# Only the first four sequences of x loaded before the first stage; scratch pads zeroed in the quantised feed-forward

### What does this kernel compute?

```python
# layer 0: self-attention with top-32, cross-attention with rotary positions, ternary feed-forward
x = layernorm(x + L0_attn(x))            # q, k, v = x@W.T + b; top 32 scores of each row; softmax; @Wo.T + bo
x = layernorm(x + L0_xattn(x, ctx, ctx))
x = layernorm(x + L0_ffn(x))             # activations quantised to 8 bits, weights to -1, 0, 1
# layer 1: causal self-attention, cross-attention with relative positions, binary feed-forward
x = layernorm(x + L1_attn(x))
x = layernorm(x + L1_xattn(x, ctx))      # text, image and audio parts of the context have their own keys
x = layernorm(x + L1_ffn(x))
```

### What was edited?

`start` loads x for the first four sequences alone, as its first transfer, and the weights behind it. The other three groups of four sequences are loaded by `sparse_attention`, behind the `keyed` weights, each with a semaphore on which TensorE and GpSimd wait before their first use of the group. The zeros and the six transfers that write the padding move from `start` to `ffn_quantised`.

```diff
+X_GROUP = 4
 # sparse_attention
+        x_loaded = [None] + [buf.sem(f"x_loaded{i}") for i in range(1, B // X_GROUP)]
 ...
-            load_group(1)
+            for i in range(1, B // X_GROUP):
+                these = slice(i * X_GROUP, (i + 1) * X_GROUP)
+                sp.dma_start(x[:, these, :], a["x"][these].rearrange("b s e -> s b e")).then_inc(x_loaded[i], 16)
+                if i == 1:
+                    load_group(1)
             for to, source in prefetch:
 ...
             def turn_x(b):
+                if b >= X_GROUP and b % X_GROUP == 0:
+                    pe.wait_ge(x_loaded[b // X_GROUP], 16)
 ...
                 # add_bias, GpSimd
+                if b >= X_GROUP and b % X_GROUP == 0:
+                    pool.wait_ge(x_loaded[b // X_GROUP], 16)
                 nc.gpsimd.tensor_tensor(x_bias[:], x[:, b, :], b_o[:], ALU.add).then_inc(x_bias_ready, 1)
 # ffn_quantised
+        zeros, pads_ready, pads_out = buf.sb("zeros", [S, H * TEXT]), buf.sem("pads_ready"), buf.sem("pads_out")
+        @block.sync
+        def _(sp):
+            sp.wait_ge(pads_ready, 1)
+            for i in range(4):
+                row = store["spread"].shape[2] * store["spread"].shape[3]
+                sp.dma_start(store["spread"][i].rearrange("s h n -> s (h n)"), zeros[:, 0:row]).then_inc(pads_out, 16)
+            for i in range(2):
+                wide = store["rel"].shape[3] - S - MAXREL + 1
+                sp.dma_start(store["rel"][i, :, :, S + MAXREL - 1:], zeros[:, 0:H * wide].rearrange(
+                    "p (h n) -> p h n", h=H)).then_inc(pads_out, 16)
+            sp.wait_ge(pads_out, 16 * 6)
 ...
             scale_diagonal(0)
             scale_diagonal(1)
+            nc.gpsimd.memset(zeros[:], 0.0).then_inc(pads_ready, 1)
 # start
-            for to, a in loads + [(shared["x"][:], x.rearrange("b s e -> s b e"))]:
+            first = (shared["x"][:, 0:X_GROUP, :], x[0:X_GROUP].rearrange("b s e -> s b e"))
+            for to, a in [first] + loads:
                 sp.dma_start(to, a).then_inc(loaded, 16)
-            sp.wait_ge(pads_ready, 1)
-            for i in range(4):
-                ...
-            for i in range(2):
-                ...
             sp.wait_ge(loaded, 16 * (len(loads) + 1))
-            sp.wait_ge(pads_out, 16 * 6)
 ...
-            nc.gpsimd.memset(zeros[:], 0.0).then_inc(pads_ready, 1)
```

More of the change, by code:

```diff
@@ L1691, in ffn_quantised_weights, with ffn_quantised @@
     return w, loads
-def ffn_quantised(nc, shared, name, weights):
+def ffn_quantised(nc, shared, name, weights, store):
     x, ident = shared["x"], shared["ident"]
@@ L2706, in _, with start @@
             staggered(pool, body)
-def start(nc, shared, x, loads, store):
+def start(nc, shared, x, loads):
     with ExitStack() as ctx:
@@ L2713, in start @@
         loaded, zeroed, ident_ready = buf.sem("loaded"), buf.sem("zeroed"), buf.sem("ident_ready")
-        zeros, pads_ready, pads_out = buf.sb("zeros", [S, H * TEXT]), buf.sem("pads_ready"), buf.sem("pads_out")
         block = ctx.enter_context(nc.Block())
@@ L2718, in _ @@
         def _(sp):
-            for to, a in loads + [(shared["x"][:], x.rearrange("b s e -> s b e"))]:
+            first = (shared["x"][:, 0:X_GROUP, :], x[0:X_GROUP].rearrange("b s e -> s b e"))
+            for to, a in [first] + loads:
                 sp.dma_start(to, a).then_inc(loaded, 16)
-            sp.wait_ge(pads_ready, 1)
-            for i in range(4):
-                row = store["spread"].shape[2] * store["spread"].shape[3]
-                sp.dma_start(store["spread"][i].rearrange("s h n -> s (h n)"), zeros[:, 0:row]).then_inc(pads_out, 16)
-            for i in range(2):
-                wide = store["rel"].shape[3] - S - MAXREL + 1
-                sp.dma_start(store["rel"][i, :, :, S + MAXREL - 1:], zeros[:, 0:H * wide].rearrange(
-                    "p (h n) -> p h n", h=H)).then_inc(pads_out, 16)
             sp.wait_ge(loaded, 16 * (len(loads) + 1))
-            sp.wait_ge(pads_out, 16 * 6)
         @block.gpsimd
         def _(pool):
-            nc.gpsimd.memset(zeros[:], 0.0).then_inc(pads_ready, 1)
             nc.gpsimd.memset(shared["ident"][:], 0.0).then_inc(zeroed, 1)
@@ L2775, in build @@
                     keyed, keyed_loads = relative_context_weights(Buffers(nc, one, "ctxp", semaphores), a)
-                    start(nc, shared, a["x"], first_loads, store)
+                    start(nc, shared, a["x"], first_loads)
                     start_anew(nc, semaphores)
@@ L2786, in build @@
                 start_anew(nc, semaphores)
-                ffn_quantised(nc, shared, "l0ff", quantised)
+                ffn_quantised(nc, shared, "l0ff", quantised, store)
                 start_anew(nc, semaphores)
```

### Where does the old version spend its time?

One profiled execution on the slowest core, in us unless ns is written; L12 is line 12 of the kernel. 1 busy time (PEld: TensorE's weight loads), 2 busy tenths in 40 slices (PEclk: granted clock), 3 DMA queues, 4 the chain that ended last, 5 costly groups with the idle time before them and its releaser, 6 DMA issues. The chain is left out here.

```text
span 1924.6 us, 48598 instructions
## 1 busy us (share of the span) xinstructions
PE 1699.2 (88%) x16548; PEld 1275.2 (66%) x16548; DVE 1310.4 (68%) x4860; ACT 1000.7 (52%) x3354; POOL 765.4 (40%) x1377
## 2 busy tenths in 40 slices
PE   2999999999868988985999799669999999998698
PEld 2666666666435655653999577547777777776687
DVE  1999999999344555554788577457777777777322
ACT  1666666666413443445333355367676767674343
POOL 1334444444311111110111465257777777775122
PEclk9999999999879999997999899879999999999899
DMA  8723424323324222210000000266666666662200
GB/s 216 248 105 110 136 95 148 106 89 127 128 66 133 69 68 71 68 36 2 2 1 2 1 2 2 59 140 174 166 170 170 171 169 168 169 171 67 95 18 18
DMA packets 215883, 190.20 MB, mean 99 GB/s; under 512 B 148452, under 2 KB 190260, under 8 KB 215636
## 3 DMA queue, kind: packets, MB, share of 16 engines
q1 hardware_dynamic: 192916, 136.08, 25.7%
q10 hardware_dynamic: 22720, 51.00, 9.2%
HBM read 94.42 MB, written 76.28 MB: 89 GB/s over the span
## 5 line engine op out<-in xcount | busy, mean ns | idle before, releaser
L2483 POOL TENSOR_SCALAR l1xa_probs<-l1xa_probs,l1xa_inverse,l1xa_gain 112x282 f32<-112x282 f32 (+2 forms) x768 | 347.3, 471 | 160.3 <-DVE l1xa_inverse L2410 160.3
L1588 DVE TENSOR_REDUCE l0xa_less_old<-l0xa_ps_r 112x2 f32<-112x750 f32 x128 | 114.3, 936 | 115.8 <-PE l0xa_ps_r L1408 115.6
L2337 ACT ACTIVATE l1xa_probs<-l1xa_ps_s,l1xa_neg_max 112x282 f32<-112x282 f32 (+1 forms) x512 | 191.7, 386 | 0.0
L1078 DVE MATCH_REPLACE8 l0sa_left<-l0sa_top,l0sa_left 128x112 f32<-128x112 f32 x672 | 167.0, 259 | 0.7 <-issue 0.5
L1134 POOL TENSOR_TENSOR l0sa_probs<-l0sa_kept,l0sa_exps 128x448 f32<-128x448 f32 x64 | 65.1, 1018 | 256.1 <-issue 188.0
L2417 DVE COPY l1xa_probsT<-l1xa_ps_r 128x448 f32<-128x448 f32 x256 | 143.3, 616 | 19.6 <-PE l1xa_ps_r L2222 17.1
L2337 ACT ACTIVATE l1xa_probs<-l1xa_text,l1xa_neg_max 112x77 f32<-112x77 f32 x256 | 93.3, 364 | 116.7 <-DVE l1xa_neg_max L2402 116.7
L2222 PE MATMUL l1xa_ps_r<-all_ident,l1xa_probs 112*96 112x112 f32 (+2 forms) x1024 | 134.3, 277 | 14.6 <-DVE l1xa_probsT L2417 7.1
L1076 DVE MAX8 l0sa_top<-l0sa_left 128x8 f32<-128x112 f32 x672 | 136.3, 262 | 0.3
L888 PE MATMUL l0sa_ps_r<-l0sa_audio,ctxp_w_k_audio 128*128 128x282 f32 x512 | 136.4, 405 | 0.2
L896 PE MATMUL l0sa_ps_r<-ctxp_w_v_audio,l0sa_audio 128*126 128x512 f32 (+1 forms) x288 | 135.7, 599 | 0.4
(11 more groups left out here) (270 smaller groups left out, 3995.9 us busy)
## 6 DMA issues: line engine op xcount, KB each, us to landing
scratch_k<-l0sa_keys SPq DMA_DIRECT2D x32, 750.0 KB, 4.1
l1xa_kT<-scratch_k ACTq DMA_DIRECT2D x64, 375.0 KB, 4.7
scratch_v_audio<-l0sa_values SPq DMA_DIRECT2D x32, 504.0 KB
scratch_rel<-l1xa_rel SPq DMA_DIRECT2D x32, 444.5 KB, 6.7
l1xa_v<-scratch_v_audio ACTq DMA_DIRECT2D x32, 384.0 KB
l1xa_skew<-scratch_rel SPq DMA_DIRECT2D x32, 269.5 KB, 3.4
scratch_spread<-l1xa_probs SPq DMA_DIRECT2D x64, 134.8 KB, 5.7
l0xa_context<-in_ctxT SPq DMA_DIRECT2D x16, 375.0 KB, 3.7
```

The lines of the kernel that those rows point to most:

```text
L1078: ins = nc.vector.match_replace(left[:, n % 2, i, :], top8[:, n % 2, i, r, :], source[:, i, :], TAKEN)
L1588: nc.vector.tensor_reduce(less_old[:, b % 2, first:first + NQ + 1:NQ], banks(("query", n, half))[:S, :, 0:CTX], AX_X, ALU.max, negate=True ...
L2337: last = nc.scalar.activation(probs[:, n % PROBS, h, to:end], sources[j], ACT.Exp, bias=neg_max[:, n % 2, j, h:h + 1], accum_out=total[:, ...
L2483: last = nc.gpsimd.tensor_scalar(at, at, inverse[:, n % 2, j, h:h + 1], gain[:, j:j + 1], ALU.mult, ALU.mult)
```

### How long did it take before?

| what | value |
|---|---|
| median of 3 runs | 1926.92 us (1925.13 to 1930.23) |
| the profiled execution's own time | 1926.43 us |
| its span | 1924.6 us |
| TensorE busy | 1699.2 us (88%) |
| VectorE busy | 1310.4 us (68%) |
| ScalarE busy | 1000.7 us (52%) |
| GpSimd busy | 765.4 us (40%) |
| bytes moved by DMA | 190.20 MB |

### What happened to the run time?

The edit saved 0.68% of the run time.

| | before | after |
|---|---|---|
| median of 7 runs | 1926.92 us (1925.13 to 1931.4) | 1915.82 us (1912.15 to 1920.08) |
| ratio, 95% interval | | 0.9932 (0.9916 to 0.9948) |
| the profiled execution's own time | 1926.43 us | 1915.82 us |
| its span | 1924.6 us | 1914.0 us |

By the ratio the kernel is 0.68% faster, that is 13.1 us of 1926.92 us (interval 10.0 to 16.2 us). The medians in the table differ by 11.1 us, which lies in this interval.

A forecast was written before the change was run, and what follows sets the result against it. The prediction took DMA alone to bound the first 29 us. Starting the first stage 19.3 us earlier, with later stages following rigidly, gave 1926.9 - 19.3 = 1907.6 us, range 1904.0 to 1912.0 us.

The forecast's parts named there:

- the start stage is bound by DMA and would end at 10.0 us: Start stage: DMA alone bounds the first 29 us; last load lands at 8.7 us, first stage starts 19.3 us earlier.
- the other bound: Start stage: if the last load takes 6.4 us to land, the first stage starts at 12.9 us, a gain of 16.4 us.
- off the path: First stage: the late x groups, 1344 KB or about 4 us of DMA, queue behind weights needed sooner and delay nothing.
- 0 to 1 us would pay for both additions: Late x loads in the first stage plus padding writes and memset in the quantised feed-forward: together 0 to 1 us.
- later stages follow rigidly: All stages after the start: they shift earlier by the same 19.3 us, giving 1907.6 us.
- The rival by TensorE's clock: Stretches like 890 to 920 us, granted 0.60, lose 12 us each; two more give 1931.6 us; no chance of its own.

### Why was the prediction wrong?

The forecast was 1907.6 us, a gain of 19.3 us; measured were 1915.82 us, by the ratio a gain of 13.1 us (10.0 to 16.2 us).

The main cause of the outcome: the first stage starts 19.25 us earlier, and 6.9 us of that are lost again some 50 us into it, because the 1344 KB of x that now load there delay SyncE's first store of computed values. That store is issued 46.65 us into the stage instead of 39.75 us. The first stage also computes the values of layer 1's cross-attention and keeps them in an SBUF buffer of three slots until SyncE stores them; when all three are full, ScalarE waits 6.1 us for the first store to land, TensorE waits 4.1 us for ScalarE, and then works for 5 us at a granted clock of 0.58. The kernel with the x loads moved behind those stores took 1906.77 us (ratio 0.9907, interval 0.9888 to 0.9926) and had no such wait; with x left in place and the two stores issued by ScalarE it took 1904.77 us (ratio 0.9902, interval 0.9884 to 0.9921). Both are about what was forecast for the change. Their intervals touch that of the change (0.9916 to 0.9948), but the traces are apart: at the first addition of x to the first stage's output (the residual sum) these two kernels are 20.7 and 19.8 us ahead of the kernel before, the changed one 13.2 us.

- **That the start stage is bound by DMA and would end at 10.0 us: right, the exact figure with some luck.** TensorE's first instruction came at 10.02 us. The last bias landed 4.0 us after its issue, where 3.5 us were taken (and 6.4 us as the other bound), and from its landing to the first instruction it took 0.85 us instead of 1.3 us; the two errors cancel.
- **That the three late groups of x lie "off the path": wrong, and this is the step that failed.** Their size was put at about 4 us of DMA, at 324 GB/s, and it was asked whether the weights ahead of them or the fourth sequence would come late. Neither did: the changed kernel's trace has no wait for them. What stood behind them in SyncE's program was not asked: after the loads come the stores that free the slots. In the kernel before the first store is issued at 69.00 us, directly behind the last small load, although the values had been ready for 9 us, and the copy that reuses the slot starts at 76.41 us. In the changed kernel the store was issued at 56.66 us and the copy that waited for it started at 61.69 us, 5 us later; with the same 5 us the slack before was about 76.4 - 74.0 = 2.4 us, an estimate from those rows. By it a delay of 4 us would already have been too much. And the delay was 6.9 us: from the stage's first load to the store the DMA engines moved 13.2 MB before and 14.6 MB after, the difference being x, but at 312 instead of 331 GB/s. Had x cost the 4.2 us that it takes at 331 GB/s, TensorE would have waited about 4.1 - 2.7 = 1.4 us, an estimate.
- **That 0 to 1 us would pay for both additions: wrong for x, right for the padding.** The padding went out in the opening of the quantised feed-forward, with six transfers and a memset of 1.12 us. From the last residual sum of the stage ahead to the first of this one it took 46.4 us, 46.9 us before, and from its first to its last residual sum 128.0 us, 128.4 us before.
- **That later stages follow rigidly: right within what one execution varies.** The lead is 13.2 us at the first residual sum of the first stage, 12.9 us at the end of the second and 13.8 us at the end of the third, close to the 13.1 us by which the times differ. The first trace then loses 5.0 us in the opening of the fifth stage (87.9 us instead of 82.9 us); a second trace of the same kernel (82.6 us) and four of its variants (82.5 to 83.0 us) do not.
- **The rival by TensorE's clock** (two long stretches at a low clock, 1931.6 us) did not come about as told. Its price of 12 us for a stretch also counted time in which TensorE had nothing to do: it was busy for 10.8 us of those 30 us. A short stretch did come, about 5 us of work long, and only as a consequence of the wait: 2.8 us of the 6.9 us. TensorE was at full clock until it waited, and from 61.5 to 64.0 us the granted clock was 0.50, which is 1.2 GHz. The Trainium skill, page "TensorE: Matmul & The Clock Gate", Part 1, says that an idle array goes down to 1.2 GHz, half of its 2.4 GHz; the trace agrees, with that 0.50 behind a wait of 4.1 us.

How the gain divides: with the padding alone moved and the whole of x still loaded first, the first stage began at 17.5 us and the kernel took 1915.50 us (ratio 0.9955, interval 0.9939 to 0.9970). The padding gave 11.7 us of the earlier start, and the cut of x another 7.5 us. But at the first residual sum the kernel with the padding alone moved is 13.4 us ahead and the changed one 13.2 us: loading x late as it was done gave nothing in all that far, and the ratios of the two kernels (0.9955 and 0.9932, with intervals that overlap) are not clearly apart.

What SyncE was held by is settled as far as this: with the same x groups issued through ScalarE's queue at about the same times, ScalarE's wait stayed at 5.6 us and the ratio at 0.9933 (SyncE reached its store 45.5 us into the stage instead of 46.65 us). The Trainium skill, page "DMA: Bandwidth & Descriptors", section "Issuing engines are not separate DMA queues", says that transfers begun by any engine share the same 16 DMA engines and that another issuing engine saves only the time of issue, which it calls "usually small relative to the DMA itself". The x groups bear that out. The stores do not fit "usually small": with the two stores moved to ScalarE the first was issued at 39.75 us instead of 56.66 us, because what was saved was the wait behind load issues that SyncE was held by. Why the DMA engines move less per microsecond with the late x among the loads stays open (284 GB/s, fully busy, in the 11 us after the last two groups of x were issued; 240 GB/s for x alone, from 9 to 14 us of the kernel with only the padding moved), and so does how much may be under way before an issue of SyncE is held.

### What carries over to other kernels?

When loads are moved out of a prologue into a running stage, look at what comes after them in the issuing engine's program, above all at stores that free buffers: read the time from "data ready" to "store issued" and the slack from there to the slot's reuse, since here that slack, and not the first use of the moved data, set what could be added. Put such loads behind the first stores, or give the stores to an engine that is not held by loads. Writes that nobody reads for a thousand microseconds belong in a stage whose DMA engines are idle.

### What did the runs show of the hardware that was not expected?

- A load issue on SyncE can itself take long when the DMA engines are full: 9.31 us for one of the context loads before, 5.38 us for a bias of layer 1 after (3.43 us before), 8.18 us for the same bias with x on ScalarE's queue; the first ten issues of the start stage took 0.4 to 0.5 us each.
- x moves slowly even with the DMA engines fully busy: 240 GB/s alone, against 331 GB/s in the first stage before. With its 1344 KB among them, SyncE was through with the first stage's loads 6.9 us later, not 4 us.
- x in one transfer of 1792 KB took 11.5 us to land with nothing queued behind it, and 12.5 us with the padding behind it, so it was x that held the start up to 17.5 us, and the padding only from there on. The same padding went out in the quantised feed-forward by issues that ended at 908.4 us, and neither the opening of that stage (46.4 us, 46.9 us before) nor the rest of it (128.0 us, 128.4 us before) took longer.
- A wait of 4.1 us on TensorE cost 6.9 us, as the 5 us of work behind it ran at a granted clock of 0.58.
